# Products of zeros on TensorE ahead of the first transpose of a fused language-model block

### What is the reference?

```
base = emb_table[token_ids];  dom = domain_map[token_ids]
h = base + 0.1 * sum over d of (dom == d) * (base @ W_exp[d].T) @ W_proj[d].T
q, k, v = projections of layernorm(h)
h = h + softmax(q k^T / (sqrt(16) * exp(beta)) + bias) v @ Wo.T + bo
n = layernorm(h);  logits = n @ Wg + bg
out = h + (n @ We + be) * softmax(logits)[argmax(logits)]
```

### What does the change do?

A tile of 128 x 256 bf16 zeros is written by VectorE as the first instruction of its program. TensorE waits for it and then runs 56 products of 128 x 128 by 128 x 256 on it, into a PSUM bank that the first real user starts anew. The filler behind them grows from 26 to 170 instructions. A product is two instructions (a weight load and a matmul).

```diff
+        warm_bf = sb("warm_bf", [128, 256], BF16)
...
+        warm_ready = sem("warm_ready")
...
+            dve.memset(warm_bf[:, :], 0.0).then_inc(warm_ready, 1)
+
             def step(chunk_of):
...
-            for _ in range(26):
+            def run_in():
+                pe.wait_ge(warm_ready, 1)
+                for _ in range(56):
+                    pe.matmul(ps[:, 0, 0:256], warm_bf[:, 0:128], warm_bf[:, :], start=True, stop=True)
+
+            run_in()
+            for _ in range(170):
                 pe.nop(hint="fill", nofuse=True)
```

### What did one profiled run look like?

One profiled execution on the slowest core, in us unless ns is written; L12 is line 12 of the kernel. 1 busy time (PEld: TensorE's weight loads), 2 busy tenths in 40 slices (PEclk: granted clock), 3 DMA queues, 4 the chain that ended last, 5 costly groups with the idle time before them and its releaser, 6 DMA issues.

```text
span 528.5 us, 26839 instructions
## 1 busy us (share of the span) xinstructions
PE 489.8 (93%) x11850; PEld 463.2 (88%) x11850; DVE 417.0 (79%) x889; ACT 333.0 (63%) x650; POOL 335.9 (64%) x488
## 2 busy tenths in 40 slices
PE   1989899999999999999999999999999999989783
PEld 1789799999999999999999999999999999889672
DVE  2778678888888887888888888887888888877784
ACT  3366566776677676766676676766766766666441
POOL 5585667776667766677667666666677654543540
PEclk9999899999999999999999999999999999998897
DMA  6010000010111111101111111101111000000011
GB/s 203 25 41 24 24 22 24 24 43 24 43 44 42 45 32 34 43 24 43 43 43 42 34 33 43 43 24 44 43 42 43 24 24 24 24 22 24 24 41 61
DMA packets 14648, 20.50 MB, mean 39 GB/s; under 512 B 2373, under 2 KB 12487, under 8 KB 14535
## 3 DMA queue, kind: packets, MB, share of 16 engines
q1 hardware_dynamic: 11462, 10.36, 5.9%
q0 software_dynamic: 3072, 8.43, 5.8%
HBM read 10.39 MB, written 8.39 MB: 36 GB/s over the span
## 4 chain that ended last, share of the span: by engine, by line
PE 89%; issue 3%; DVE 3%; ACT 2%; POOL 1%; DMA 1%; DVEq 0%; POOLq 0%
PE ps L910 34%; PE ps L897 26%; PE ps L882 9%; PE ps L1019 9%; PE ps L1003 8%; PE ps L994 2%; PE ps L931 1%; DMA row<-table,id_sb 1%; POOL row L302 1%; DVE ln_raw L689 0%; ACT xn L454 0%; DVE base_lo L665 0%; ACT k_slots L503 0%; DVE xn_lo L677 0%; DMA id_sb<-ids 0%
## 5 line engine op out<-in xcount | busy, mean ns | idle before, releaser
L340 POOL TENSOR_TENSOR expert_lo<-expert_t,expert_hi 128x512 fp32r<-128x512 f32 x32 | 41.2, 1287 | 86.8 <-ACT expert_hi L489 86.8
L364 POOL TENSOR_TENSOR attention<-probs,prob_inv 128x1024 f32<-128x1024 f32 x32 | 61.4, 1918 | 34.4 <-DVE prob_inv L753 34.4
L503 ACT ACTIVATE k_slots<-ps,k_bias,const_sb 128x256 f32<-128x256 f32 x128 | 61.7, 563 | 26.4 <-PE ps L897 26.4
L302 POOL DMA_INDIRECT row<-table,id_sb x64 | 64.8, 1013 | 17.3 <-issue 14.5
L454 ACT ACTIVATE xn<-h,ln_shift,ln_rstd 128x256 f32<-128x256 f32 x128 | 69.3, 593 | 0.9 <-POOL ln_shift L334 0.9
L735 DVE TENSOR_REDUCE score_max<-ps 128x32 f32<-128x1024 f32 x32 | 39.2, 1224 | 22.8 <-PE ps L1003 22.7
L1003 PE MATMUL ps<-k_slots,q_t 32*32 32x64 f32 x4096 | 51.4, 224 | 6.0 <-issue 5.9
L748 DVE TENSOR_REDUCE prob_sum<-probs 128x32 f32<-128x1024 f32 x32 | 39.0, 1220 | 20.5 <-ACT probs L523 20.3
L1019 PE MATMUL ps<-probs_t,v_sb 32*32 32x64 f32 x4096 | 48.1, 226 | 7.4 <-issue 4.1
L1003 PEld LDWEIGHTS ps<-k_slots,q_t 32*32 32x32 f32 x4096 | 42.6, 103 | 11.8 <-issue 9.0
L1019 PEld LDWEIGHTS ps<-probs_t,v_sb 32*32 32x32 f32 x4096 | 41.2, 103 | 13.4 <-issue 7.1
(11 more groups left out here) (124 smaller groups left out, 1807.3 us busy)
## 6 DMA issues: line engine op xcount, KB each, us to landing
out<-out_sb SPq DMA_DIRECT2D x32, 256.0 KB, 2.9
row<-table,id_sb POOLq DMA_INDIRECT x64, 3.4
out_sb<-w_proj SPq DMA_DIRECT2D x1, 256.0 KB, 2.8
out_sb<-w_exp SPq DMA_DIRECT2D x1, 256.0 KB, 3.0
h<-wo SPq DMA_DIRECT2D x1, 256.0 KB, 2.7
wf_sb<-we SPq DMA_DIRECT2D x1, 256.0 KB, 3.2
h<-wq SPq DMA_DIRECT2D x1, 256.0 KB, 4.1
h<-wk SPq DMA_DIRECT2D x1, 256.0 KB, 4.5
```

What stands on the lines that cost most here:

```text
L302: pool.indirect_dma_start(row[c.quad][:, t, :], None, table, bass.IndirectOffsetOnAxis(id_sb[:, 2 * c.k + t:2 * c.k + t + 1], 0))\
L340: pool.tensor_tensor(expert_lo[c.par][:, :, :], expert_t[c.par][:, :, :], expert_hi[c.par][:, :, :].bitcast(FP32), ALU.subtract)\
L364: pool.tensor_tensor(attention[c.par][:, :, :], probs[c.par][:, :, :], prob_inv[c.par][:, :].unsqueeze(2).to_broadcast([128, 32, BLOCK]), ...
L503: last = act.activation(k_slots[c.par][:, a, s, :], ps_k[:, a, :], ACT.Identity, scale=in_slot[:, s:s + 1], bias=k_bias[:, s, a:a + 1])
```

### How fast was the old version?

| what | value |
|---|---|
| profiled execution, time | 530.35 us |
| profiled execution, span of the trace | 528.5 us |
| PE busy | 489.8 us (93%) |
| DVE busy | 417.0 us (79%) |
| POOL busy / ACT busy | 335.9 us (64%) / 333.0 us (63%) |
| first matmul starts | 9.85 us |
| mean granted TensorE clock | 0.985 |
| DMA queue for instructions (q8) | 96 packets, 1.57 MB |

### What did the forecast say?

The front was bounded by the wait for rows, then by a chain of slow TensorE work and saves. About 3.5 us gained there, less fillers and a nearly full VectorE, leaves about 2.2 us: 527.9 us, range 525.9 to 530.0.

### Did it help?

Run time went up by 1.9%.

The kernel with the change takes 539.83 us (median of 7 runs, 535.92 to 541.79) against 529.18 us for the kernel before in the same comparison (7 runs, 526.47 to 534.5). The ratio is 1.0193 with a 95% interval of 1.0157 to 1.0229: about 10 us slower. The profiled execution took 535.92 us and is the shortest of the seven; its span is 534.0 us.

The account below looks back on a forecast made before the run.

Parts of the forecast that it names:

- TensorE waits for rows that land at about 9.7 us: At the start, TensorE has nothing to do until the first rows land at 9.72 us.
- the products would end at 9 to 10 us and raise the clock: Before the first transpose, 56 products begun at about 1 us take the slow stretch into the wait, ending at 9 to 10 us.
- 170 fillers may last up to 2.5 us and hold the first transpose about 1 us: Behind the products, fillers at 14.5 ns each hold the first transpose about 1 us beyond the landing of the rows.
- The strongest way to the other side: Clock rises only after some 11 us of work; first transpose 5 us late, faster clock returns 3.5 us: about 531.6 us.
- the faster clock would give the front 3.5 us: First chunks: two expert products at the fast pace save 2.9 us, transposes beside them perhaps 0.8 us; about 3.5 us gained.
- VectorE passes on only a part: From about 18 us VectorE is nearly full with weight splits, 1.93 of 2 us busy, so it passes on part of the gain.
- some 2.2 us would remain at the end: Whole kernel: about 2.2 us of the front's 3.5 us gain remains after the fillers and VectorE take some back.
- the steady part carries a difference of the front to the end: After the front, TensorE is 93% busy over the span, so the steady part carries the remaining 2.2 us to the end.
- delay nothing later by themselves: The 256 additional instructions, 112 of the products plus 144 fillers, cause no delay later in the kernel.

### Why was the prediction wrong?

The main cause of the measured outcome: the 170 filler instructions take 74 ns each, one after the other on TensorE's sequencer, 12.6 us in all, and the first transpose stands behind them. It starts at 20.22 us instead of 9.85 us, 10.4 us late, and the kernel is 10.65 us slower (539.83 against 529.18 us, ratio 1.0193). Fillers alone, 282 of them and no product, ended at 21.6 us and gave nearly the same ratio to the kernel before, 1.0209 (539.47 us); the same number of instructions as 128 short products and 26 fillers had the first transpose at 10.13 us and gave 530.82 us, no difference to the kernel before that is clear of noise (ratio 0.9983).

Point by point:

- That TensorE waits for rows that land at about 9.7 us, and that work put ahead of them costs nothing by itself as long as it ends before, held. In the changed kernel the rows landed at 9.85 us.
- That the products would end at 9 to 10 us and raise the clock held: they ended at 9.57 us, and from 6 us on their step was half of that at the start.
- The step that failed is the price of the fillers: "170 fillers may last up to 2.5 us and hold the first transpose about 1 us". The price of 14.5 ns was taken from a stretch of dense matmuls and weight loads. A filler is another kind of instruction, and its step measured 74 ns, five times as much; 12.6 us, and the hold was 10.4 us. The trace of the kernel before had the number: its 26 fillers start between 0.8 and 2.7 us, 76 ns apart. They appear in no table of busy time; they are in the view of their source line, and the price was not taken from there. The hold did not follow from the prediction's own terms either: 2.5 us laid behind products that end at 9 to 10 us are 1.8 to 2.8 us past the rows at 9.72 us, unless they overlap the products, of which it says nothing.
- The strongest way to the other side was named as a first transpose 5 us late and 531.6 us, by a clock that rises late. The kind of loss was right, its cause was not: the clock rose in time, and the fillers alone were enough for 10.4 us.
- That the faster clock would give the front 3.5 us (its terms of 2.9 and 0.8 us make 3.7 us) did not come about in the changed kernel, because during the fillers the granted clock fell to 0.50 and the first expert product, the 12 matmuls behind the first transpose, took its 2.90 us of before. With few fillers the front gained less than that, measured at the first `h1_bo`, an addition that POOL makes once per chunk and that came at 41.45 us before. With the 56 products and 26 fillers the clock stayed up until 28 us and the addition came at 39.76 us, 1.7 us earlier. With 128 products of 80 columns it came at 40.39 us, 1.1 us earlier, and with 128 of 112 columns at 41.41 us. In these two the clock fell again at 12.5 to 13.2 us, after TensorE's gaps around the first transpose; what made it fall is not shown.
- That VectorE passes on only a part, as it is nearly full with the splits of the weights, held in kind. In the kernel with 112 columns the clock was up for the expert product of chunk 1, but from 17.68 to 20.79 us the chain of waits ran over VectorE's cast of the mask and its splits, and its first addition that makes `h` came only 0.6 us earlier (22.18 against 22.82 us). A second fall of the clock then took back what was left: the expert product that begins at 29.28 us took 2.73 us, and the one at 30.21 us in the kernel before 1.70 us.
- That some 2.2 us would remain at the end was not seen. With 128 short products the ratio was 0.9983 (0.9939 to 1.0026), which still holds a gain of 2.2 us, 0.4%; with the wider ones it was 1.0008 (0.9980 to 1.0037), which does not. The kernel whose clock stayed up longest, 56 products and 26 fillers, lost over 50 us in another place, so whether such a clock shortens the whole kernel stays open.
- That the steady part carries a difference of the front to the end held for the medians: 10.4 us late gave 10.65 us, 11.9 us late gave 10.5 us. In the single profiled executions the lateness of `h1_bo` shrinks on the way, from 10.1 to 5.4 us in the changed kernel and from 11.8 to 8.6 us with 282 fillers; how much of that belongs to the kernel and how much to the one execution was not separated.
- That the 256 additional instructions "delay nothing later by themselves" held for 256. With 112 more (56 products, 26 fillers) the kernel took 596.72 us and with 144 more (170 fillers, no product) 590.48 us; TensorE stood 46.9 and 45.8 us inside the context products, 128 small matmuls per chunk, with nothing in the profile that released it. With 256 more the same line shows 3.0 to 4.1 us in each of four kernels, and 4.1 us before. Why the one number costs this and the other does not is not shown.

### What carries over to other kernels?

An instruction that the tables of busy time leave out still takes its turn: before adding a hundred of them ahead of work that others wait for, read the first and last start of those that are already there. Filler that has to stand in a program for its length is best spent on instructions that the engine can run quickly, or placed where the engine waits anyway; here 26 fillers cost nothing in a wait of 9 us, and 170 ended 10 us behind it, while 128 short products, 256 instructions, were done in 7.2 us. When a program's length is changed in an experiment, look whether the later parts stayed as they were, or the experiment measures something else: here 112 or 144 more instructions cost over 50 us far behind the change, and 256 more did not.

### What did the runs show of the hardware that was not expected?

A filler is recorded as 13 ns long in every run, yet the fillers start 73 to 76 ns apart, with 26, 170 or 282 of them: 0.8 to 2.7 us, 0.8 to 13.1 us and 0.8 to 21.6 us.

The number of instructions ahead moves idle time by tens of microseconds far behind: 26 and 282 instructions give 3 to 4 us inside the context products, 138 and 170 give 46 to 47 us, in 25 to 27 pieces of up to 2.2 us. The instruction queue moved 1.57 MB in 96 packets before, 16.4 KB each, and 97 packets with 256 more instructions. The Trainium skill, "Runtime: NRT & Kernel Launch", section "Instruction fetch mechanics", says that instructions are refilled in blocks of 16 KiB, 256 instructions; the packets and the harmless step of 256 agree with it. The same section calls the cost of crossing a block boundary mostly hidden; the pieces of up to 2.2 us here, if they are such crossings, are not. That a block boundary falls into the context product in the kernels with 138 and 170 is argued from these counts, not shown.

The granted clock can read 1.00 while TensorE runs at 1.2 GHz: with 282 fillers and no products the record reads 1.00 for the first 50 us, and yet the first transpose took 1.08 us, as long as at the granted 0.50 of the changed kernel. The level is told by the step of the matmuls, not by the reading alone. And a fall is not settled by the length of the gaps alone: with 128 products of 80 columns and gaps of 1.89 and 1.39 us around the first transpose it fell at about 13 us, with 56 products and 26 fillers and gaps of 1.63 and 1.39 us it stayed up until 28 us.
